# Transposing every fourth quantized tile by DMA in the last layer of a language-model tower

## The edit

The tiles with n % 4 == 3 (16 of the 64, the last one among them) leave TensorE's transposes and ScalarE's copy out. VectorE writes their rounded values to `q4`, and SyncE issues one transposing DMA of 128 x 1024 bf16 (256 KB) from `q4` to `qt4`, both in SBUF, ahead of its wait for the tile three before. The products of these tiles read `qt4`. The counts that the other tiles wait for skip the moved ones.

```diff
--- before.py
+++ after.py
@@ -910,6 +910,8 @@
         big = sb("big", [P, 2, DIM], BF16)
         q = sb("q2", [P, 2, DIM], BF16)
         qt = sb("qt", [P, 2, KT, P], BF16)
+        q4 = sb("q4", [P, DIM], BF16)
+        qt4 = sb("qt4", [P, KT, P], BF16)
         o = sb("o", [P, NO, DIM], FP32)
         v = pb("v2", [P, DIM], FP32)
         qp = pb("qp", [P, 2, KT * P], BF16)
@@ -921,6 +923,9 @@
          v_ready, big_ready, w_ready, hb_ready, q_ready, qp_ready, qt_ready, acc_ready, o_ready) = (sem("f_" + n) for n in names)
         h2_in = [sem(f"f_h2_in{j}") for j in range(NIN)]
         o_out = [sem(f"f_o_out{j}") for j in range(NO)]
+        qt4_in = sem("f_qt4_in")
+        moved = lambda n: n % 4 == 3
+        turned = lambda n: n + 1 - (n + 1) // 4
         block = ctx.enter_context(nc.Block())
         h2v = d["h2"].rearrange("(b p) c -> p b c", p=P)
         ov = d["out"].rearrange("(b p) c -> p b c", p=P)
@@ -929,6 +934,11 @@
         def _(sp):
             sp.dma_start(bias[:, :], d["ffn_b"].to_broadcast([P, DIM])).then_inc(bias_in, 16)
             for n in range(BATCH):
+                if moved(n + 3) and n + 3 < BATCH:
+                    sp.wait_ge(q_ready, n + 4)
+                    if n >= 4:
+                        sp.wait_ge(acc_ready, n)
+                    sp.dma_start(qt4[:, :, :], q4[:, :], transpose=True).then_inc(qt4_in, 16)
                 sp.wait_ge(o_ready, n + 1)
                 sp.dma_start(ov[:, n, :], o[:, n % NO, :]).then_inc(o_out[n % NO], 16)
             for j in range(NO):
@@ -954,7 +964,9 @@
                 act.dma_start(h2[:, n % NIN, :], h2v[:, n, :]).then_inc(h2_in[n % NIN], 16)
 
             def qt_copy(n):
-                act.wait_ge(qp_ready, n + 1)
+                if moved(n):
+                    return
+                act.wait_ge(qp_ready, turned(n))
                 if n >= 2:
                     act.wait_ge(acc_ready, n - 1)
                 nc.scalar.activation(qt[:, n % 2, :, :], qp[:, n % 2, :].rearrange("p (k t) -> p k t", k=KT),
@@ -1005,20 +1017,25 @@
             pe.wait_ge(identb_ok, 1)
 
             def transposes(n):
+                if moved(n):
+                    return
                 pe.wait_ge(q_ready, n + 1)
                 if n >= 2:
-                    pe.wait_ge(qt_ready, n - 1)
+                    pe.wait_ge(qt_ready, turned(n - 2))
                 for k in range(KT):
                     t = nc.tensor.transpose(qp[:, n % 2, k * P:(k + 1) * P], q[:, n % 2, k * P:(k + 1) * P], identb[:, :])
                 t.then_inc(qp_ready, 1)
 
             def products(n):
-                pe.wait_ge(qt_ready, n + 1)
+                if moved(n):
+                    pe.wait_ge(qt4_in, 16 * (n // 4) + 16)
+                else:
+                    pe.wait_ge(qt_ready, turned(n))
                 if n >= 2:
                     pe.wait_ge(o_ready, n - 1)
                 for h in range(2):
                     for k in range(KT):
-                        t = nc.tensor.matmul(acc[:, n % 2, h * HD:(h + 1) * HD], qt[:, n % 2, k, :],
+                        t = nc.tensor.matmul(acc[:, n % 2, h * HD:(h + 1) * HD], qt4[:, k, :] if moved(n) else qt[:, n % 2, k, :],
                                              wq[:, k, h * HD:(h + 1) * HD], start=k == 0, stop=k == KT - 1)
                 t.then_inc(acc_ready, 1)
 
@@ -1069,9 +1086,12 @@
 
             def rounded(n):
                 dve.wait_ge(w_ready, n + 1)
-                if n >= 2:
-                    dve.wait_ge(qp_ready, n - 1)
-                nc.vector.scalar_tensor_tensor(q[:, n % 2, :], big[:, n % 2, :], FLOOR, v[:, :], ALU.max, ALU.subtract,
+                if moved(n):
+                    if n >= 4:
+                        dve.wait_ge(qt4_in, 16 * (n // 4))
+                elif n >= 2:
+                    dve.wait_ge(qp_ready, turned(n - 2))
+                nc.vector.scalar_tensor_tensor(q4[:, :] if moved(n) else q[:, n % 2, :], big[:, n % 2, :], FLOOR, v[:, :], ALU.max, ALU.subtract,
                                                reverse1=True).then_inc(q_ready, 1)
 
             def output(n):
```

## What the kernel has to compute

```python
def _L0_ffn_ref(x, weight, bias):
    ...
    xm = x.reshape(-1, x.shape[-1])
    fp8_x, x_inv_scale = quantize_tensorwise(xm)
    fp8_wt, w_inv_scale = quantize_tensorwise(weight.T)
    acc = jnp.matmul(fp8_x.astype(jnp.float32), fp8_wt.astype(jnp.float32))
    out = acc * (x_inv_scale * w_inv_scale) + bias.astype(jnp.float32)
...
h = _L0_tok_ref(x, L0_tok_lora_down, L0_tok_lora_up)
h = h + _L0_attn_ref(_layernorm(h, axis=-1), ...)
h = h + _L0_ffn_ref(_layernorm(h, axis=-1), L0_ffn_weight, L0_ffn_bias)
```

## Where the time went without the edit

| | |
|---|---|
| median of three runs | 2884.0 us (2883.13 to 2884.22) |
| the profiled execution's own time | 2883.44 us |
| its span in the profile | 2881.5 us |
| busy in 2720 to 2760 us (40 us of the last layer) | TensorE 39.79, VectorE 37.45, ScalarE 33.49, GpSimd 23.51 us |
| DMA engines in the same stretch | busy 78%, 272 GB/s |
| granted TensorE clock in the same stretch | 1.00 of full speed |

### Its profile

The page is one execution under the profiler, slowest core; times in us unless marked ns, Lnnn a source line. Parts: engine busy times, 40 slices in busy tenths (PEclk is TensorE's granted clock), DMA queues, the critical chain, the costliest instruction groups (busy, mean ns, idle before and its releaser), DMA issues. The chain is left out here.

```text
span 2881.5 us, 49440 instructions
## 1 busy us (share of the span) xinstructions
PE 2638.6 (92%) x20084; PEld 1885.9 (65%) x20114; DVE 2762.7 (96%) x1593; ACT 2255.2 (78%) x4030; POOL 2623.5 (91%) x907
## 2 busy tenths in 40 slices
PE   1899999999898999999999989899999999995999
PEld 1666767767676767676666767676767766662554
DVE  7899999999999999999999999999999999987998
ACT  3869797878788787969787877878796978756886
POOL 6799999999999999999999999999999999893564
PEclk9999999999999999999999999999999999997999
DMA  5002020101001020202010100102020201005776
GB/s 144 2 2 89 2 89 2 74 17 59 31 18 72 1 89 2 88 2 88 2 61 29 58 32 16 74 2 88 2 89 1 88 2 59 30 1 206 269 271 226
DMA packets 43587, 178.41 MB, mean 62 GB/s; under 512 B 7192, under 2 KB 8992, under 8 KB 35168
## 3 DMA queue, kind: packets, MB, share of 16 engines
q1 hardware_dynamic: 29760, 136.87, 12.6%
q10 hardware_dynamic: 11552, 37.85, 3.9%
q0 software_dynamic: 2048, 0.53, 0.6%
HBM read 106.53 MB, written 67.63 MB: 60 GB/s over the span
## 5 line engine op out<-in xcount | busy, mean ns | idle before, releaser
L415 POOL TENSOR_TENSOR s_hs<-s_hs,cbc 128x2048 f32<-128x2048 f32 x512 | 2312.3, 4550 | 73.4 <-DVE s_hs L817 70.3
L817 DVE TENSOR_TENSOR_SCAN s_hs<-da,slot 128x1024 f32<-128x1024 f32 x1024 | 2254.6, 2265 | 23.6 <-PE slot L648 20.2
L514 ACT ACTIVATE da<-dtt,s_aneg 128x508 f32<-128x508 f32 x2048 | 1284.3, 706 | 30.2 <-DVE s_hs L817 26.3
L648 PE MATMUL slot<-diag,u_tok 64*128 64x256 f32 x8192 | 1173.2, 405 | 97.5 <-DVE s_hs L817 87.5
L677 PE MATMUL yp<-s_ident,s_hs 128*128 128x128 f32 x8192 | 1121.7, 280 | 8.8 <-POOL s_hs L415 7.9
L677 PEld LDWEIGHTS yp<-s_ident,s_hs 128*128 128x128 f32 x8192 | 886.8, 142 | 307.3 <-issue 252.7
L648 PEld LDWEIGHTS slot<-diag,u_tok 64*128 64x128 f32 x8192 | 714.2, 188 | 372.2 <-DVE s_hs L817 186.8
L944 POOL TENSOR_TENSOR h_bias<-h_in,bias 128x1024 f32<-128x1024 f32 x64 | 150.3, 2350 | 127.9 <-DVE o L1082 108.4
L450 ACT ACTIVATE ez<-pp,knee 128x1024 f32<-128x1024 f32 x64 | 71.1, 1111 | 248.6 <-PE pp L685 248.5
L534 ACT ACTIVATE diag<-id,bmat 128x64 f32<-128x64 f32 x1024 | 250.7, 336 | 0.0
L1021 PE MATMUL acc<-s_wq,qt 128*128 128x512 bf16 x994 | 229.9, 380 | 1.7 <-issue 0.2
(11 more groups left out here) (145 smaller groups left out, 1337.4 us busy)
## 6 DMA issues: line engine op xcount, KB each, us to landing
cbc<-c_scratch SPq DMA_DIRECT2D x64, 1024.0 KB, 4.6
h_scratch<-h2o SPq DMA_DIRECT2D x16, 2048.0 KB, 6.8
h_in<-h_scratch ACTq DMA_DIRECT2D x64, 512.0 KB, 4.2
out_h<-o SPq DMA_DIRECT2D x64, 512.0 KB, 3.0
s_hs<-in_ffn_wT ACTq DMA_DIRECT2D x8, 512.0 KB, 9.4
s_eraw<-in_lora_down,s_idx POOLq DMA_INDIRECT x64, 3.7
s_wst<-part SPq DMA_DIRECT2D x6, 129.5 KB
c_scratch<-ct SPq DMA_DIRECT2D x16, 32.0 KB, 1.6
```

The lines of the kernel that those rows point to most:

```text
L415: nc.gpsimd.tensor_tensor(h, h, cbc[:, 4 * n:4 * n + 4, :].rearrange("p n (b t) -> p b n t", b=GB), ALU.mult).then_inc(p_ready, 1)
L514: m = nc.scalar.activation(da[:, gi % NDA, :, i, 1:SEQ], dtt[:, (k // 2) % 2, k % 2, :].rearrange("p (b t) -> p b t", b=GB)[:, :, 1:SEQ], ...
L648: m = nc.tensor.matmul(to[:, :, half * HALF:(half + 1) * HALF], ut[rows, (k // 2) % 2, 2 * pr + half, (k % 2) * P:(k % 2 + 1) * P], diag[r ...
L817: nc.vector.tensor_tensor_scan(hs[:, u % NHS, :], da[:, (u // 2) % NDA, 2 * (u % 2):2 * (u % 2) + 2, :, :].rearrange("p b n t -> p (b n t) ...
```

## Forecast, written ahead of the run

TensorE's own work bounded the last stage, with the loop through v nearly as long; 0.36 us saved in each of sixteen groups, 5.8 us, gave about 2878 us at best, 2879 us likeliest, range 2877 to 2925 us.

## Measured

Run time went up by 1.2%.

The changed kernel takes 2918.3 us (median of 4 runs, 2915.5 to 2927.6) against 2884.1 us: ratio 1.0125, 95% interval 1.0113 to 1.0137. It is slower, by 34 us. The profiled execution took 2919.8 us, its span is 2918.0 us against 2881.5 us.

A forecast was written before the change was run, and what follows sets the result against it.

The forecast's parts named there:

- three chances: Whole kernel: 0.25 of faster by over 0.2%, 0.32 of within 0.2%, 0.43 of slower by over 0.2%.
- The saving: Last stage: four tiles fall from 15.60 to 15.24 us, 0.36 us a group; sixteen groups save 5.8 us.
- The room: Moved tile: q ends at 2723.90, products could start at 2729.18 without its transposes, so the DMA has 5.3 us.
- The landing: Transposing DMA: fits if it lands like plain transfers of twice its 256 KB, 3.0 and 4.2 us beside the same traffic.
- The strongest way to the other side: Transposing DMA in many small pieces takes 8 us: TensorE waits 2.7 us in 16 groups, 43 us, about 2921 us.

## Review

### Why the prediction was wrong

The prediction was 2879 us, a little faster; the measured time is 2918.3 us, 34 us slower than before. Slower had the largest of its three chances, 0.43, so the doubt was in it; the cause was not.

**The main cause.** The 256 KB transpose lands too late for the products that need it, after 7.6 us in the median where there was room for some 5.3 us, because a load of 512 KB is issued 0.26 us behind it. In the group looked at, the DMA engines moved 165 GB/s while the transpose was under way (272 GB/s in the layer before the change), and 80 GB/s or less in every slice of some 2.5 us of it. With that load alone issued one tile later, all bytes and waits kept, the transpose landed after 4.2 us, TensorE no longer waited for it, and the kernel took 2879.5 us (ratio 0.9983, interval 0.9974 to 0.9993). The change itself brought the load there: as ScalarE skips its 1.02 us copy for this tile, it comes to its next load early, so that two loads are issued within 2 us, around the transpose, where they were 3.90 us apart.

**The saving: right.** Four tiles were to fall from 15.60 us of TensorE's work to the 15.24 us of the loop through the buffer v (ScalarE writes it, and VectorE's two passes free it), 5.8 us over the layer, to about 2878 us. With the wait taken away (the products of these tiles read what the transpose before had brought), v started every 3.82 us, right behind the pass that frees it, so four tiles took 15.28 us and the kernel 2878.6 us, 5.3 us less than its kernel before; with the one load put off it took 2879.5 us.

**The room: right.** The transpose was said to have 5.3 us from the end of q to the products. In one group of the trace it was issued at 2725.15, and TensorE's work ahead of the products ended at 2733.82 - 3.24 = 2730.58, 5.4 us behind. It landed after 8.39 us, 3.0 us too late.

**The landing: the step that failed.** It was put as "Plain transfers of twice its 256 KB land in 3.0 and 4.2 us beside the same traffic" and so "one that lands as a plain one does fits". The transpose landed after 7.6 us in the median, and up to 8.7 us. Two things were wrong in that step. First, the traffic was not the same: the skipped copy moved a load up against the transpose. ScalarE's missing work was dismissed as off TensorE's chain, and it was never asked which DMA ScalarE would issue sooner for it. Second, the landings of before are those of transfers spread one tile apart: after the change the loads themselves land after 5.0 us and not 4.2, the stores after 4.6 and not 3.0. That alone costs nothing: with the one load put off the loads landed after 5.2 us and the stores after 4.1 us, and the kernel was faster than before. The transpose as such was no trouble: alone at the end of the kernel it took 3.06 us, and with the loads thinned to an eighth 3.2 us in the layer.

The Trainium skill says in "DMA: Bandwidth & Descriptors", section "Issuing engines are not separate DMA queues", that transfers of different issuing engines run on the same 16 DMA engines and interleave. The trace agrees: while one transpose from SyncE was under way for 8.4 us, packets of ScalarE's loads took 63.3% of the DMA engines' time. The Trainium skill's "Advanced Engine Details and Errata", section "X-Bar Transpose (TRN2)", calls transpose DMAs "as fast as regular DMAs"; alone the measured one took 3.06 us and a plain copy of the same 256 KB 2.3 us, so the measurement differs somewhat, and either would have fitted.

**The strongest way to the other side: near in time by luck.** A transpose of 8 us "in many small pieces" was to cost 16 waits of 2.7 us, 43 us, and to end at 2921 us. The landing of 7.6 to 8.7 us was near that, but the time is made of other terms: waits of 32.1 us in all, in 13 groups, and about 10 us of products at a lower clock behind six of them, which had no place in the sum. By idle and busy time from 2640 us on, TensorE is idle 31.8 us longer and busy 4.7 us longer, 36.5 us, the difference of the two spans; the 4.7 us are the slow products and some 2 us that aren't traced, less the 7.2 us of transposes saved. Waits put too high and a clock left out made up for each other. And the reason given, the pieces, is not enough by itself, for the same pieces land after 4.2 us once the load is out of the way.

**Rivals that fell.** That transposes hurt by slowing the other transfers: with all 16 kept and only the products' wait removed the kernel is faster than before, at 300 GB/s. That any traffic makes them late: with the stores cut to an eighth the transpose still landed after 7.3 us and the kernel took 2912.4 us.

**What stays open.** Why the transpose and the load hold each other up: a plain copy of 256 KB in the transpose's place, beside the same load, wasn't tried, so its small pieces may have a part in it. In the kernel whose products read the transpose before, and so don't wait, the second load also follows the transpose by 0.26 us, and yet the transposes land after 5.9 us and not 7.6 us; which change in the pattern of transfers makes that difference wasn't isolated. The loss itself varies: one run with five DMAs more behind the last store had 24.2 us of waits. Nor was it tried whether the load ahead of the transpose matters.

### What to carry to other kernels

An engine off the critical path that loses work does its next things sooner, and if one of them is a DMA issue, list what that transfer now runs beside. When a DMA is put on the path with a few microseconds of room, take its landing time from the transfers that will surround it at its place, and place the others by hand: here one 512 KB load a tile later turned 1.2% slower into 0.2% faster. Price a wait of TensorE with its aftermath, as products behind a wait may run at the lower clock: here six of 13 waits cost 1.7 us more that way.

### What the runs showed of the hardware that was not expected

- A transposing DMA of 128 x 1024 bf16 from SBUF to SBUF is cheap when alone: 3.06 us, 2.44 us for half and 2.28 us for a quarter of it, against 2.3 us for a plain copy of the whole. SyncE's queue is occupied for 1.2 to 1.3 us by its issue, against 0.57 us for the plain copy's.
- A transpose with a 512 KB load issued 0.26 us behind it did not share a steady rate with it: the DMA engines moved 165 GB/s over its 8.3 us, and 80 GB/s or less in each slice of some 2.5 us; with the load put off they moved 256 GB/s over 4.3 us.
- Cutting the stores, on the transpose's own queue, to an eighth moved its landing only from 7.6 to 7.3 us; cutting the loads, on the other queue, moved it to 3.2 us.
- The products after a wait took 5.31 us and not 3.62 us in six cases of 13, with a mean granted clock of 0.64 in the one shown; after another wait of some 3.3 us the clock was at 1.00.
